# First attention of a two-layer model: tables loaded in parts, fewer rows turned by TensorE

## The edit

The table and weights of the next pair are loaded in five parts, one behind the moves of each of the first five groups of a pair: each part is 384 columns for both heads, and the first three parts carry one weight block each. TensorE turns the first head's row only in every fourth step; in the other steps VectorE transposes it into `flat`, which has four rows now, and every second group moves four rows instead of three. The waits are adapted, and VectorE's wait for the old moves comes one transpose earlier in such a group.

```diff
+    TURN_EVERY = 4
+    TABLE_PARTS = 5
+    TABLE_PART = TABLE_W // TABLE_PARTS
     def flat_rows(m, h):
-        return FLAT_ROWS * (m // 2) + (h if m % 2 == 0 else 1 + h + 1)
+        before = 2 * m - (m + TURN_EVERY - 1) // TURN_EVERY
+        return before + (h if m % TURN_EVERY == 0 else h + 1)
...
+            def load_part(pair, part):
+                parity = pair % 2
+                sources = (Wq[:, pair * P:(pair + 1) * P], Wkv[:, pair * P:(pair + 1) * P],
+                           Wkv[:, L0_HEADS * DH + pair * P:L0_HEADS * DH + (pair + 1) * P])
+                if part < 3:
+                    sp.dma_start(W[:, parity, part, :], sources[part]).then_inc(weights_in[parity], 16)
+                lo, width = part * TABLE_PART, TABLE_PART
+                for h in range(2):
+                    sp.dma_start(table[:, parity, h, lo:lo + width],
+                                 toeplitz_rows(S.bias_vec, 2 * pair + h, lo, width)).then_inc(tables_in[parity], 16)
             def move(G):
-                sp.wait_ge(flat_turned, FLAT_ROWS * (G + 1))
+                sp.wait_ge(flat_turned, flat_rows(PER_GROUP * G + 1, 1))
+                rows = slice(1 if PER_GROUP * G % TURN_EVERY == 0 else 0, 2 * PER_GROUP)
...
-                        sp.dma_start(probsT[dst * BLOCK:(dst + 1) * BLOCK, G % GROUP_RING, 1:4, src, :],
-                                     flat[src * BLOCK:(src + 1) * BLOCK, G % FLAT_RING, :, dst, :]).then_inc(moved[G % 2], 16)
+                        sp.dma_start(probsT[dst * BLOCK:(dst + 1) * BLOCK, G % GROUP_RING, rows, src, :],
+                                     flat[src * BLOCK:(src + 1) * BLOCK, G % FLAT_RING, rows, dst, :]).then_inc(moved[G % 2], 16)
...
-                if part == 0 and 0 < pair < L0_PAIRS - 1:
-
-                    sp.wait_ge(biased, 2 * TILE_STEPS * BATCH * pair)
-                    load(pair + 1)
-
+                if part < TABLE_PARTS and 0 < pair < L0_PAIRS - 1:
+                    if part == 0:
+                        sp.wait_ge(biased, 2 * TILE_STEPS * BATCH * pair)
+                    load_part(pair + 1, part)
...
-                if m % PER_GROUP == 0:
+                if m % TURN_EVERY == 0:
                     turn_probs(m)
...
-                    dve.wait_ge(tables_in[parity], 32 * (u // 4 + 1))
+                    dve.wait_ge(tables_in[parity], 32 + 32 * TABLE_PARTS * (u // 4))
...
-                if s == 0 and G >= FLAT_RING:
+                if s == 0 and (h == 0 or m % TURN_EVERY == 0) and G >= FLAT_RING:
                     dve.wait_ge(moved[G % 2], 256 * (G // 2))
-                dve.transpose(flat[:, G % FLAT_RING, 2 * h + s - 1, :, :].rearrange("p q (k j) -> p q k j", j=BLOCK),
+                dve.transpose(flat[:, G % FLAT_RING, 2 * h + s, :, :].rearrange("p q (k j) -> p q k j", j=BLOCK),
```

More of the change, by code:

```diff
@@ L46, with toeplitz_rows @@
     pass
-def toeplitz_rows(vec, head):
-    row = vec[ds(head, 1), 0:TABLE_W]
-    return bass.AP(row.tensor, row.offset, [[1, P], [1, TABLE_W]])
+def toeplitz_rows(vec, head, first=0, width=TABLE_W):
+    row = vec[ds(head, 1), first:first + width]
+    return bass.AP(row.tensor, row.offset, [[1, P], [1, width]])
 def backwards(tensor, last, n):
@@ L249, in bias_attention @@
     PV_LAG = 4
-    FLAT_ROWS = 3
+    TURN_EVERY = 4
     BLOCK = 32
@@ L280, in bias_attention @@
         inv = held.enter_context(nc.sbuf_tensor("row_inv", [P, RING, 2], FP32))
-        flat = held.enter_context(nc.sbuf_tensor("flat", [P, FLAT_RING, FLAT_ROWS, QUADS, PER_QUAD], FP32))
+        flat = held.enter_context(nc.sbuf_tensor("flat", [P, FLAT_RING, 2 * PER_GROUP, QUADS, PER_QUAD], FP32))
         probsT = held.enter_context(nc.sbuf_tensor("probsT", [P, GROUP_RING, 2 * PER_GROUP, QUADS, PER_QUAD], FP32))
@@ L405, in turn_probs @@
                 pe.wait_ge(probs_scaled, 2 * m + 1)
-                if m >= PER_GROUP:
-                    pe.wait_ge(turned_copied, m // PER_GROUP)
+                if m >= TURN_EVERY:
+                    pe.wait_ge(turned_copied, m // TURN_EVERY)
                 for kb in range(KB):
@@ L416, in pv @@
                 if part == 0:
-                    pe.wait_ge(turned_copied, G + 1)
+                    pe.wait_ge(turned_copied, PER_GROUP * G // TURN_EVERY + 1)
                     pe.wait_ge(moved[G % 2], 256 * (G // 2 + 1))
@@ L463, in bias_max @@
                 if t == 0 and u % BATCH == 0:
-                    dve.wait_ge(tables_in[parity], 32 * (u // 4 + 1))
+                    dve.wait_ge(tables_in[parity], 32 + 32 * TABLE_PARTS * (u // 4))
                 dve.wait_ge(scores_ready, m + 1)
                 if m >= RING:
-                    if (m - RING) % PER_GROUP == 0 and h == 0:
-                        dve.wait_ge(probs_turned, (m - RING) // PER_GROUP + 1)
+                    if (m - RING) % TURN_EVERY == 0 and h == 0:
+                        dve.wait_ge(probs_turned, (m - RING) // TURN_EVERY + 1)
                     else:
@@ L507, in _ @@
                     invert_sum(m + LOOK, 0)
-                if (m + 1) % PER_GROUP == 1:
+                if (m + 1) % TURN_EVERY != 0 and m + 1 < STEPS:
                     turn_flat(m + 1, 0)
@@ L541, in copy_turned @@
                 G, s = divmod(m, PER_GROUP)
-                act.wait_ge(probs_turned, G + 1)
+                act.wait_ge(probs_turned, m // TURN_EVERY + 1)
                 if G >= GROUP_RING:
```

## What the kernel has to compute

```python
q = (x @ Wq).reshape(b, n, h, d).transpose(0, 2, 1, 3)
kv = x @ Wkv
k, v = jnp.split(kv, 2, axis=-1)
dots = jnp.einsum('bhid,bhjd->bhij', q, k) * scale
dots = dots + _rel_bias(rel_emb, n)[None]
attn = jax.nn.softmax(dots, axis=-1)
out = jnp.einsum('bhij,bhjd->bhid', attn, v)
out = out.transpose(0, 2, 1, 3).reshape(b, n, h * d)
return out @ Wo + bo
...
x = x + _L0_attn_ref(_layernorm(x, axis=-1), ...)
```

## The kernel as it stood

| | |
|---|---|
| time, median of 3 runs | 1424.28 us (1417.23 to 1432.01) |
| time of the profiled execution, and its span | 1423.51 us, span 1421.6 us |
| mean granted clock of TensorE | 0.905 of full |
| busy in the span: TensorE, VectorE, ScalarE, GpSimd | 1225.0, 1002.9, 650.5, 592.0 us |
| moves of `flat` to `probsT` | 1024 DMAs of 96 KB, first issued at 49.3 us, last at 755.9 us |
| loads of bias tables | 16 DMAs of 960 KB |

### One profiled run, no edit

One profiled execution on the slowest core, in us unless ns is written; L12 is line 12 of the kernel. 1 busy time (PEld: TensorE's weight loads), 2 busy tenths in 40 slices (PEclk: granted clock), 3 DMA queues, 4 the chain that ended last, 5 costly groups with the idle time before them and its releaser, 6 DMA issues. The chain is left out here.

```text
span 1421.6 us, 21164 instructions
## 1 busy us (share of the span) xinstructions
PE 1225.0 (86%) x7037; PEld 734.2 (52%) x7037; DVE 1002.9 (71%) x2439; ACT 650.5 (46%) x1270; POOL 592.0 (42%) x344
## 2 busy tenths in 40 slices
PE   5899899999999999999985999995598887966566
PEld 2344555454554555545543666662366665844444
DVE  4778688787887878878873444447489888264796
ACT  2666466565665656656641222223277773002221
POOL 1776567675776767767660000001123332010143
PEclk9999999999999999999996899996699997576597
DMA  5355756657566575665552100001000001010000
GB/s 177 91 145 144 196 144 184 156 148 199 149 182 158 148 196 146 185 159 146 147 149 54 31 12 23 22 1 31 1 1 2 3 1 23 23 45 1 0 8 22
DMA packets 139144, 129.88 MB, mean 91 GB/s; under 512 B 22556, under 2 KB 136160, under 8 KB 138992
## 3 DMA queue, kind: packets, MB, share of 16 engines
q1 hardware_dynamic: 139042, 128.60, 35.0%
HBM read 26.64 MB, written 1.23 MB: 20 GB/s over the span
## 5 line engine op out<-in xcount | busy, mean ns | idle before, releaser
L528 POOL TENSOR_TENSOR probs<-probs,row_inv 128x1024 f32<-128x1024 f32 x256 | 479.6, 1895 | 225.2 <-DVE row_inv L477 225.2
L537 ACT ACTIVATE probs<-probs,neg_max 128x1024 f32<-128x1024 f32 x256 | 293.6, 1148 | 282.0 <-DVE neg_max L472 282.0
L472 DVE CUSTOM_DVE_ANT_0 probs<-scores,bias_table 128x1024 f32<-128x1024 f32 x256 | 301.2, 1212 | 31.0 <-PE scores L351 30.5
L425 PE MATMUL out_ps<-probsT,v 128*64 128x256 f32 x2048 | 262.5, 401 | 28.9 <-issue 23.1
L351 PE MATMUL scores<-kT,qT 64*128 64x512 f32 x1024 | 256.0, 618 | 14.4 <-DVE neg_max L472 14.2
L485 DVE STREAM_TRANSPOSE flat<-probs 128x1024 f32<-128x1024 f32 x192 | 234.0, 1230 | 38.8 <-DMA probsT<-flat 37.0
L425 PEld LDWEIGHTS out_ps<-probsT,v 128*64 128x64 f32 x2048 | 144.1, 142 | 182.1 <-issue 102.2
L351 PEld LDWEIGHTS scores<-kT,qT 64*128 64x128 f32 x1024 | 88.7, 187 | 132.1 <-issue 71.8
L660 PE MATMUL hidden_ps<-XT,w 128*128 128x512 f32 x256 | 118.5, 606 | 0.4 <-DVE hidden L743 0.4
L871 POOL TENSOR_TENSOR l_probs_n<-l_probs,l_inv 128x1024 f32<-128x1024 f32 x32 | 60.6, 1895 | 138.7 <-DVE l_inv L1000 138.7
L477 DVE RECIPROCAL row_inv<-row_sums 128x1 f32<-128x1 f32 x256 | 39.2, 153 | 84.8 <-ACT probs L537 84.8
(11 more groups left out here) (272 smaller groups left out, 1647.3 us busy)
## 6 DMA issues: line engine op xcount, KB each, us to landing
probsT<-flat SPq DMA_DIRECT2D x1024, 96.0 KB, 2.2
bias_table<-bias_vec SPq DMA_DIRECT2D x16, 960.0 KB, 7.4
w<-in_L_ffn_w SPq DMA_DIRECT2D x16, 128.0 KB, 2.1
X<-in_L_attn_x SPq DMA_DIRECT2D x2, 512.0 KB, 5.2
w_qkv<-in_L_attn_Wkv SPq DMA_DIRECT2D x16, 64.0 KB, 2.1
w2s<-in_L_ffn_w SPq DMA_DIRECT2D x8, 128.0 KB, 2.2
slot_rows<-rank_dram SPq DMA_DIRECT2D x2, 512.0 KB
out<-X SPq DMA_DIRECT2D x4, 256.0 KB, 2.3
```

Source lines behind the costliest of these rows:

```text
L425: last = pe.matmul(out_ps[h * DH:(h + 1) * DH, cols], v[:, b, kb, h * DH:(h + 1) * DH], probsT[:, slot, 2 * h:2 * h + 2, :, kb * BLOCK:(kb ...
L472: dve.tensor_tensor_reduce(probs[:, m % RING, h, :], scores[:, h, :], table[:, parity, h, t * P:t * P + SEQ], -1.0, 3e38, ALU.add, ALU.min ...
L528: pool.tensor_tensor(probs[:, m % RING, h, :], probs[:, m % RING, h, :], inv[:, m % RING, h:h + 1].broadcast_to([P, SEQ]), ALU.mult).then_ ...
L537: act.activation(probs[:, m % RING, h, :], probs[:, m % RING, h, :], ACT.Exp, bias=neg_max[:, m % RING, h:h + 1], scale=-1.0, accum_out=su ...
```

## Measured

The edit cost 2.0% of the run time.

The changed kernel takes 1454.18 us, median of 4 runs (1452.84 to 1454.45), beside 1425.82 us (median of 4) for the kernel before: a ratio of 1.0201, 95% interval 1.0147 to 1.0256. It is slower by 28 us. The profiled execution took 1452.84 us, with a span of 1451.1 us.

A forecast was written before the change was run, and what follows sets the result against it. The prediction took the full sync queue to bound the first attention: 8 us won in six loaded pairs plus another 8 us in groups without a load made a 16 us gain, so 1408 us, range 1380 to 1438.

The forecast's parts named there:

- That the queue is full: First attention: the sync queue puts out 52 moves in 34.62 us, 0.666 us each, and never stands idle for long.
- 35 us less on TensorE: First attention: 32 of 64 turns go, 1.09 us each; the estimate is 16 us, not the 50 TensorE's work would allow.
- VectorE has room for 39 us more: First attention: 32 added transposes of 1.23 us fit VectorE's slack of 6.4 us in 40, eating much of the gain.
- the sum for a loaded pair: Sync queue, first attention: a loaded pair takes at least 88 us against 89.4 measured, so six pairs win 8 us.
- The 21 us from the end of the burst: Loaded pairs: VectorE's 5.28 us wait for moves behind a load goes with loads in parts, at most 21 us in all.
- The 8 us in groups without a load: First attention: about 0.35 us won in each of some 22 groups without a load, another 8 us.
- The way to the other side: Sync queue: four-row issues at 0.70 us, not 0.60, 512 of them add 51 us, about 1459 us; slower by over 1%: 0.22.

## Afterwards

### Why the prediction was wrong

The main cause of the measured 28 us: the sync queue, which issues every DMA of this attention, was already full before the change, and the loads in parts put 48 more issues on it. They took 31.4 us of it (78 load issues of 46.0 us in place of 30 of 14.6 us) with 2.9 us more of gaps. Adding 48 DMAs of 4 KB, which nobody reads, to the kernel before gave +26 us (1452.87 us). In the changed kernel, issuing each table part as one DMA for both heads, 30 issues fewer, took 15 us off (1438.99 us); issuing the parts from ScalarE's queue took 36 us off (1418.12 us, 8 us faster than the kernel before).

The forecast was 1408 us (1380 to 1438), a gain of 16 us. Point by point:

- **That the queue is full was right**, and so was that 35 us less on TensorE would not all come back as time; none of it did. The turns fell by 35.0 us and TensorE became idle for 5 us in 40 instead. That VectorE has room for 39 us more (38.0 measured) held as long as the loads are in parts: the sync queue waited for its transposes for 0.4 us in all.
- **The step that failed is the sum for a loaded pair**, a pair of heads during which the next pair's table is loaded. The sum took 88 us as the queue's floor, out of 128 moves at 0.64 us and 13 loads at 0.45 us, and credited the distance from the measured 89.4 us as a gain. Measured is 94.5 us ((617.0 - 144.4) / 5, from the first weight issue of the first loaded pair to that of the last). Two terms were too small. A move costs 0.67 us of queue with its gap, (637.6 + 53.5) / 1024, and the prediction itself had read 0.666 us from the trace of before, then put 0.64 into its sum: beside the median of 0.60 us there are slow issues (36 above 0.7 us, 47 before), and taking the undivided load away lowered the moves' sum by only 3.5 us in all. That is 128 x 0.03 = 4 us a pair. And a load issue costs 0.59 us on average, not 0.45: 30 of the 78 follow directly on a move, at about 0.59 us each, and 8 were slow ones of 11.3 us together. With the gaps that is some 2.4 us a pair. With the 0.666 us that it had read, the sum would have given 128 x 0.666 + 13 x 0.45 = 91 us, above the 89.4 us of before, and no gain.
- **The 21 us from the end of the burst did not exist.** The prediction put the 3.4 us by which a loaded pair is longer than one without a load (89.4 against 86) down to VectorE's wait of 5.28 us behind the undivided load. But 2.6 of the 3.4 us are the load's own five issues on the sync queue, and in the kernel before that queue waited for VectorE for only 1.9 us in all, so hardly more than this could come back. The wait itself ended with a move issued at 159.04 us, which landed 4.1 us later (median 2.2 us): some 2 us of it are the slower landing behind the load, the rest is the full queue, which issued that move no sooner. A full queue before and a full queue after means that the difference is that of their issues, and 8 more a pair were already counted. The right sum starts from the measured pair, 89.4 us, and adds the issues: with its own 0.45 us it would have given 93 us and a slower kernel.
- **The 8 us in groups without a load did not come either**: the first pair, which issues none between its moves, took 86.0 us before and 86.6 us after from its first move to the next pair's. The pairs without a load are the first and the last, which makes 16 groups and not the 22 of the sum.
- **The way to the other side had nearly the right time (1459 us) and the wrong reason.** An issue of four rows was to cost 0.70 us; the median over all moves is 0.601 us (0.599 before), and groups of four rows have a mean of 0.63 us an issue, those of three 0.61 (both kinds of place 0.63 before, all with three rows).
- **What was not foreseen**: fewer turns alone, with undivided loads, was slower too, by 18 us. VectorE stood up to 9.6 us for moves behind a load, then delivered late, and the sync queue went idle for 17.2 us. In the changed kernel, with its parts, this idle time is 0.4 us, and with the parts alone the kernel was 24 us slower; that is why the losses of the halves (24 and 18 us) do not add up to 42 but to 28. How the 18 us divide between larger moves and VectorE's earlier wait was not tried.
- TensorE's waits for the third weight block (14.6 us) looked like a cause and are none: with the weights in the first part they were gone and the time was 1453.71 us.

The Trainium skill ("DMA: Bandwidth & Descriptors", section "Rules for kernel authors") says that spreading DMAs over issuing engines brings no bandwidth and saves only the sequencer's issue time. The runs agree with the second half: with the same bytes, that issue time was worth 36 us. They do not test the first: the DMA engines were 0.64 busy from 100 to 700 us before and 0.78 after, and 0.81 with ScalarE's queue, so bandwidth was not what ran out.

### What to carry to other kernels

Add up the issuing queue as an engine: issues times their mean (not median) plus gaps, over the stretch; if it closes and the queue itself waits for nobody, every added DMA costs its issue, and a wait for a landed DMA may be only where this shows. Look at the queue's own waits to tell: with fewer turns and an undivided load they grew to 17.2 us, and there the wait did cost time. Then split a load only if its pieces go to another queue, or if the number of issues stays the same. And where a resource is full, start from the measured period and add the change to it, rather than from a floor worked out from best cases.

### What the runs showed of the hardware

- A DMA issue occupies the sync queue for about the same time whatever it carries: 0.52 us (median) for 4 KB, 0.43 to 0.60 us for 192 to 960 KB, 0.60 us for the moves of 96 or 128 KB, with a gap of mostly 0.04 us behind it.
- The same table DMA often costs 0.43 us behind another of its kind and about 0.60 us as the first behind a move; weight blocks cost 0.59 us alone and 0.44 us in a row. ScalarE's queue issued the weight blocks in 0.34 us. Why was not tried.
- Some of the 1024 moves (47 in the kernel before, 36 in the one after) took 0.7 to 2.2 us to issue, about two thirds of them the fifth to the tenth of a group. What holds them up stays open.
